# A six-stage decoder kernel: weight splitting and the bias sum moved into self-attention, experts with a second gelu and pieced weights, a mixture stage with halved waits

## What was changed

Self-attention no longer has stages ahead of it: its first unit loads the weights into buffers that are not yet used, ScalarE makes the highs and VectorE the lows as the first products need them, and TensorE makes the bias products between two products of the first unit, VectorE summing them. In the experts, ScalarE runs the gelu twice, once into the plain hidden tile and once into its high part; the next expert's weights are split in four pieces, highs on ScalarE and lows on VectorE, one piece behind each output of the second half; the gathered rows are waited for by halves. In the mixture, accumulation and down product hand over halves of the output, the next gate product waits for the whole hidden tile instead of its low part, two steps of VectorE's work ahead are cut in two, and the loop body holds four tiles instead of two.

```diff
+        bias_ps = [t_ps, o_ps]
...
+        high = [w["qkv"][0][:, :, 1024 * n:1024 * n + 1024] for n in range(3)] + [w["o"][0][:, :, :]]
+        full = [probs[:, 2 * n:2 * n + 2, :, :].rearrange("p (c g) h k -> p c (g h k)", c=DC) for n in range(2)]
+        full += [vv[1][:, :, :], kT[1][:, :, :]]
+        low = [w["qkv"][1][:, :, 1024 * n:1024 * n + 1024] for n in range(3)] + [w["o"][1][:, :, :]]
+        def opening(U, r):
+            return U.i is None and U.r == r
...
+                def load(n):
+                    sp.dma_start(full[n], w_in[n].rearrange("(c p) n -> p c n", p=P)).then_inc(s_w[n], 16)
                 def emit(name, U):
                     u = U.u
                     if name == "LDX":
                         wait(sp, s_ln, U.nth(ago=2))
                         sp.dma_start(xs[u][:, :, :], token_rows(x_in, U.first(2), 2)).then_inc(s_x[u], 16)
+                        if opening(U, 0):
+                            sp.dma_start(ident, plain[0]).then_inc(s_id, 16)
+                            load(0)
+                            load(1)
+                        elif opening(U, 1):
+                            load(2)
+                            for t, src in enumerate(tables_in):
+                                sp.dma_start(table[ROWS * t:ROWS * t + ROWS, :], src).then_inc(s_tab, 16)
+                            for i in range(2):
+                                sp.dma_start(onehot[:, 64 * i:64 * i + 64, :], onehot_in[:, 64 * i:64 * i + 64, :]).then_inc(s_oh[i], 16)
+                            load(3)
+                            sp.dma_start(*plain[1]).then_inc(s_plain, 16)
...
+                def make_bias():
+                    pe.wait_ge(s_split, 5)
+                    for n in range(P // KB):
+                        if KB * n % 64 == 0:
+                            pe.wait_ge(s_oh[KB * n // 64], 16)
+                        wait(pe, s_bias, n - 1)
+                        for k in range(KB):
+                            mm = nc.tensor.matmul(bias_ps[n % 2][:, W3 * k:W3 * k + W3], onehot[:, KB * n + k, :],
+                                                  table_parts[:, :, :].rearrange("p n h -> p (n h)"), start=True, stop=True)
+                        mm.then_inc(s_bp, 1)
                 def emit(name, U):
                     u, k = U.u, name[0]
+                    if opening(U, 0):
+                        if name == "LNT":
+                            pe.wait_ge(s_id, 16)
+                        elif name in ("QP0", "QP4", "VP1", "WO0"):
+                            pe.wait_ge(s_wl[("QP0", "QP4", "VP1", "WO0").index(name)], 1)
+                        elif name == "VP0":
+                            make_bias()
...
+                def make_high(n):
+                    act.wait_ge(s_w[n], 16)
+                    nc.scalar.activation(high[n].bitcast(F32R), full[n], ACT.Copy).then_inc(s_wh[n], 1)
                 def emit(name, U):
                     u, k = U.u, name[0]
+                    if opening(U, 0) and name == "XH":
+                        make_high(0)
...
+                        if opening(U, 0):
+                            for n in range(1, 4):
+                                make_high(n)
...
+                def make_low(n):
+                    dve.wait_ge(s_wh[n], 1)
+                    nc.vector.tensor_tensor(low[n].bitcast(F32R), full[n], high[n], ALU.subtract).then_inc(s_wl[n], 1)
+                def make_bias():
+                    dve.wait_ge(s_tab, 16 * len(tables_in))
+                    left = table
+                    for n in range(3):
+                        nc.vector.tensor_copy(table_parts[:, n, :], left[:, :]).then_inc(s_split, 1)
+                        dve.wait_ge(s_split, 2 * n + 1)
+                        if n < 2:
+                            nc.vector.tensor_tensor(rest[n][:, :], left[:, :], table_parts[:, n, :], ALU.subtract).then_inc(s_split, 1)
+                            dve.wait_ge(s_split, 2 * n + 2)
+                            left = rest[n]
+                    for n in range(P // KB):
+                        dve.wait_ge(s_bp, n + 1)
+                        nc.vector.tensor_reduce(bias[:, :, KB * n:KB * n + KB].rearrange("p h k -> p k h"),
+                                                bias_ps[n % 2][:, 0:KB * W3].rearrange("p (k n h) -> p k h n", k=KB, n=3),
+                                                AX.X, ALU.add).then_inc(s_bias, 1)
+                    hold(s_bias, P // KB)
+                def copy_qk(c0, U):
+                    u = U.u
+                    wait(dve, s_qp[c0], U.nth())
+                    t, ch = divmod(2 * c0, 8)
+                    dst = (qT, kT)[t][u]
+                    nc.vector.tensor_copy(dst[:, ch:ch + 2, :].rearrange("p c t -> p (c t)"), m_ps[bank_of(f"QP{c0}", U)][:, :]).then_inc(s_qe[c0], 1)
                 def emit(name, U):
                     u, k = U.u, name[0]
+                    if opening(U, 0) and name == "X00":
+                        copy_qk(6, U)
+                        make_bias()
...
+                        if opening(U, 0):
+                            make_low(0)
+                            make_low(1)
...
+                        if opening(U, 0) and name == "QE6":
+                            return
+                        copy_qk(int(name[2]), U)
+                        if opening(U, 0) and name in ("QE1", "QE5"):
+                            make_low(2 if name == "QE1" else 3)
...
-        s_g = [sem(f"rows_gathered{u}") for u in range(2)]
+        s_g = [[sem(f"rows_gathered{u}_half{h}") for h in range(2)] for u in range(2)]
...
-                if k == 1 and half == 1 and nxt_expert:
-                    s.append(("SPW", 1 - u))
+                if half == 1 and nxt_expert:
+                    s.append(("SPW", 1 - u, k))
...
-        pre = [("GATHER", 0), ("LDW", 0), ("LDB", 0), ("SPW", 0), ("GT", 0, 0)]
+        pre = [("GATHER", 0), ("LDW", 0), ("LDB", 0), ("SPW", 0, 0), ("SPW", 0, 1), ("GT", 0, 0), ("SPW", 0, 2), ("SPW", 0, 3)]
...
+        def piece(n):
+            full, parts = ((full1, w1), (full2, w2))[n // 2]
+            rows = full.shape[1] // 2
+            at = slice(rows * (n % 2), rows * (n % 2) + rows)
+            return full[:, at, :], [[t[:, at, :] for t in parts[u]] for u in range(2)]
...
-                    elif k == "SPW":
-                        u = s[1]
-                        for n, (t, full) in enumerate(((w1, full1), (w2, full2))):
-                            pool.wait_ge(s_wh, wk.count(k, 0, 2) + (n + 1))
-                            nc.gpsimd.tensor_tensor(t[u][1][:, :, :].bitcast(F32R), full[:, :, :], t[u][0][:, :, :], ALU.subtract).then_inc(s_wl, 1)
...
-                        if half == 0:
-                            pe.wait_ge(s_g[u], 16 * NH * gathered(wk, u))
+                        pe.wait_ge(s_g[u][half], 16 * TC * gathered(wk, u))
...
-                                pe.wait_ge(s_wl, wk.count("EX", 0, 2))
+                                pe.wait_ge(s_wl, wk.count("EX", 0, 4))
...
-                        nc.scalar.activation(hidden[f % 2][:, :], hps[f % 4][:, 0:TC * P], ACT.Gelu_apprx_tanh,
-                                             bias=b1[u][:, f:f + 1]).then_inc(s_ha, 1)
+                        for to in (hidden[f % 2][:, :], hT[half][0][:, f, :].bitcast(F32R)):
+                            ins = nc.scalar.activation(to, hps[f % 4][:, 0:TC * P], ACT.Gelu_apprx_tanh, bias=b1[u][:, f:f + 1])
+                        ins.then_inc(s_ha, 1)
+                    elif k == "SPW":
+                        u, n = s[1:]
+                        if n == 0:
+                            act.wait_ge(s_w[u], 32 * loads_before(wk))
+                            wait(act, s_y, wk.count("Y", -1))
+                        full, parts = piece(n)
+                        nc.scalar.activation(parts[u][0].bitcast(F32R), full, ACT.Copy).then_inc(s_wh, 1)
...
-                        u = s[1]
-                        dve.wait_ge(s_w[u], 32 * loads_before(wk, u))
-                        for t, full in ((w1, full1), (w2, full2)):
-                            nc.vector.tensor_copy(t[u][0][:, :, :].bitcast(F32R), full[:, :, :]).then_inc(s_wh, 1)
+                        u, n = s[1:]
+                        dve.wait_ge(s_wh, wk.count(k, 1))
+                        full, parts = piece(n)
+                        nc.vector.tensor_tensor(parts[u][1].bitcast(F32R), full, parts[u][0], ALU.subtract).then_inc(s_wl, 1)
...
-                        nc.vector.tensor_copy(hT[half][0][:, f, :].bitcast(F32R), hidden[f % 2][:, :]).then_inc(s_hh, 1)
-                        dve.wait_ge(s_hh, wk.count(k, 1))
                         nc.vector.tensor_tensor(hT[half][1][:, f, :].bitcast(F32R), hidden[f % 2][:, :], hT[half][0][:, f, :],
                                                 ALU.subtract).then_inc(s_hc, 1)
...
-        AHEAD = ("LN1", "LNV", "LN2", "LN3", "XT", "XS", "RT", "RTS", "RTK", "RTC")
```

(107 more changed lines are left out.)

## The computation

```python
x = x + self_attention(layernorm(x), rel_bias, h_bias, v_bias)   # 16 heads of 64
x = x + cross_attention(layernorm(x), ctx, mask)                 # 16 heads of 16
# experts that choose their tokens: 8 experts, 1024 rows each
route_vals, routes = top_k(softmax(xf @ Ws + bs).T, N // E)
h = gelu(xf[routes] @ W1 + b1)
x = x + scatter_add((h @ W2 + b2) * route_vals)
x = x + linear_attention(layernorm(x))
x = x + cross_attention(ctx, layernorm(x), mask)
# mixture: all 16 experts of 128 hidden on every token, kept for the best 8, and a shared one
y_e = (silu(xf @ w_gate[e]) * (xf @ w_up[e])) @ w_down[e]
x = x + sum_e(combine[:, e] * y_e) + shared(xf)                  # xf = layernorm(x)
```

## Where the time went without the edit

| what | value |
|---|---|
| profiled execution | 4593.21 us, span 4591.5 us |
| mean granted TensorE clock | 0.962 of full speed |
| busy share PE / DVE / ACT / POOL | 92% / 69% / 48% / 32% |
| TensorE's granted clock in the 40 slices, tenths | 9999999999899999856999898999999999999999 |
| subtraction of 128x512 values on VectorE (moe_hT_lo) | 693 ns |
| share of the chain that ended last: PE, DVE, ACT | 11%, 10%, 3% |

### One profiled run, no edit

The page is one execution under the profiler, slowest core; times in us unless marked ns, Lnnn a source line. Parts: engine busy times, 40 slices in busy tenths (PEclk is TensorE's granted clock), DMA queues, the critical chain, the costliest instruction groups (busy, mean ns, idle before and its releaser), DMA issues. The chain is left out here.

```text
span 4591.5 us, 113404 instructions
## 1 busy us (share of the span) xinstructions
PE 4222.2 (92%) x39304; PEld 3742.3 (82%) x39304; DVE 3167.4 (69%) x11561; ACT 2183.4 (48%) x5455; POOL 1483.6 (32%) x1514
## 2 busy tenths in 40 slices
PE   4999999999799999747999797999899999999999
PEld 4999999999688888636888696888788888888887
DVE  4555555554488888765777576999867767777776
ACT  2665566656466667401222354888643332323232
POOL 2222222222255555403654234888730000000000
PEclk9999999999899999856999898999999999999999
DMA  2000000000122222102332221222210000000000
GB/s 77 22 22 26 21 21 21 24 24 19 38 73 64 74 68 70 44 0 80 86 81 50 68 78 61 81 78 79 82 57 10 19 10 20 10 20 10 11 15 10
DMA packets 190319, 197.78 MB, mean 43 GB/s; under 512 B 18304, under 2 KB 180496, under 8 KB 189968
## 3 DMA queue, kind: packets, MB, share of 16 engines
q1 hardware_dynamic: 172912, 160.84, 11.5%
q0 software_dynamic: 17152, 33.57, 3.2%
HBM read 135.62 MB, written 58.72 MB: 42 GB/s over the span
## 5 line engine op out<-in xcount | busy, mean ns | idle before, releaser
L423 POOL TENSOR_TENSOR xattn_prob<-xattn_prob,xattn_nmax 128x512 f32<-128x512 f32 x512 | 533.6, 1053 | 334.8 <-DVE xattn_nmax L625 331.3
L625 DVE CUSTOM_DVE_ANT_0 xattn_prob<-xattn_s,xattn_maskadd 128x128 f32<-128x128 f32 x2048 | 454.7, 284 | 46.2 <-PE xattn_s L486 38.9
L586 ACT ACTIVATE xattn_probT<-xattn_t 128x512 f32<-128x512 f32 x512 | 306.0, 598 | 241.8 <-PE xattn_t L506 238.4
L2197 ACT ACTIVATE moe_hT<-moe_h 128x512 fp32r<-128x512 f32 x272 | 171.9, 632 | 495.4 <-DVE moe_h L2284 495.4
L936 ACT ACTIVATE attn_prob<-attn_prob,attn_nmax 128x128 f32<-128x128 f32 x1024 | 397.1, 397 | 17.8 <-DVE attn_nmax L976 17.8
L2299 DVE SCALAR_TENSOR_TENSOR moe_acc<-moe_d,moe_comb,moe_acc 128x256 f32<-128x256 f32 x960 | 397.0, 477 | 0.0
L834 POOL TENSOR_TENSOR attn_prob<-attn_prob,attn_rinv 128x512 f32<-128x512 f32 x256 | 259.7, 1040 | 402.1 <-DVE attn_rinv L982 402.1
L2157 PE MATMUL moe_d<-moe_wdown_high,moe_hT 128*128 128x256 f32 x1088 | 314.2, 289 | 32.1 <-DVE moe_acc L2299 30.0
L506 PE MATMUL xattn_t<-ident,xattn_prob 128*128 128x128 f32 x2048 | 327.8, 283 | 5.0 <-ACT xattn_probT L586 4.6
L572 ACT ACTIVATE xattn_prob<-xattn_prob 128x512 f32<-128x512 f32 x512 | 322.1, 629 | 8.8 <-POOL xattn_prob L423 8.8
L2286 DVE TENSOR_TENSOR moe_hT_lo<-moe_h,moe_hT 128x512 fp32r<-128x512 f32 x272 | 188.4, 693 | 189.9 <-ACT moe_hT L2197 189.9
(11 more groups left out here) (349 smaller groups left out, 13303.3 us busy)
## 6 DMA issues: line engine op xcount, KB each, us to landing
xattn_cs<-ctx SPq DMA_DIRECT2D x64, 256.0 KB, 3.3
x_after_xattn<-xattn_xout SPq DMA_DIRECT2D x128, 128.0 KB, 2.3
expert_w_full<-L_ffn_W SPq DMA_DIRECT2D x16, 1024.0 KB, 6.3
attn_xs<-x SPq DMA_DIRECT2D x32, 256.0 KB, 2.7
attn_xres<-x SPq DMA_DIRECT2D x64, 128.0 KB, 2.1
x_after_attn<-attn_xout SPq DMA_DIRECT2D x64, 128.0 KB, 1.7
xattn_xs<-x_after_attn SPq DMA_DIRECT2D x32, 256.0 KB, 2.7
xattn_maskraw<-mask_Bx1xSxS_ik SPq DMA_DIRECT2D x64, 128.0 KB, 2.2
```

The costliest lines, as they stand in the source:

```text
L423: nc.gpsimd.tensor_tensor(prob[g][:, hs, :], prob[g][:, hs, :], nmax[g][:, hs].unsqueeze(2).to_broadcast([P, 4, P]), ALU.subtract).then_in ...
L586: nc.scalar.activation(probT[g % 2][h][:, :, :].rearrange("p h q -> p (h q)"), t_ps[:, :], ACT.Copy).then_inc(s_ptc, 1)
L625: nc.vector.tensor_tensor_reduce(out=prob[g][:, head, :], in0=s_ps[g % 2][head // 4][:, P * (head % 4):P * (head % 4) + P], in1=maskadd[u] ...
```

## Forecast, written ahead of the run

Nothing overlaps ahead of self-attention; in experts and mixture TensorE is nearly always busy, so only its real waits can be won. 4596 - 43 - 15 - 25 = 4513 us, 8 in 10 between 4487 and 4543.

## On the chip

Run time went down by 1.8%.

The changed kernel takes 4513.48 us (median of 4, 4511.76 to 4514.43) against 4595.86 us: a ratio of 0.9821, 95% interval 0.9804 to 0.9838.

What follows compares the result with a forecast made beforehand.

Steps and rivals of the forecast that it cites:

- 43 us from the opening: Ahead of self-attention: loads, splits and first unit run together, 54 us earlier less the bias pass and 2 us, -43 us.
- 15 from the experts: Expert stage: 33.5 us of TensorE waits fall away less 16 us of new waits at handovers, counted as -15 us.
- 25 from the mixture: Mixture stage: down products wait less for the accumulation because half-waits release them earlier, -25 us.
- The first query product: Opening: needs only its weight's load, high copy and low subtraction; near 13 us instead of 67, 54 us earlier.
- a late one-hot half: Opening: 2 us kept for a half of the one-hot table that lands late, set against the gain.
- the wait for low hidden values: Experts: TensorE's 11.0 us of waits fall away, as the low parts leave GpSimd and the activation writes the high part.
- the new pause at seven handovers: Experts: last weight piece stands behind the last output on VectorE; 2.3 us at each of seven handovers, 16 us.
- the wait for gathered rows: Experts: a third or so of TensorE's 16.7 us of waits for gathered rows falls away.
- the old waits for low weights: Experts: TensorE's 17.0 us of waits in 8 fall away, as the low parts leave GpSimd.
- the danger: Experts: handover pauses drop TensorE's clock; some 100 us at half speed adds 100 us, ending near 4613 us; slower 0.03.
- The accumulation waits: Mixture: down products waited 30.0 us in 61 pieces; half-waits release them about 0.8 us earlier, taken as -25 us.
- The loop that returns half as often: Mixture: the loop returns half as often after the change; named in the prediction but not priced.

## Review

### Why the sum came right though its three terms did not

The prediction forecast 4513 us as the sum of three terms: 43 us from the opening, 15 from the experts, 25 from the mixture. The kernel took 4513.48 us, 82.4 us less. The direction and the mechanisms were right in the main; each size was off, and that the sum came within 1 us of the measured time is luck, since the errors cancelled: in the two traces the opening gave 9 us less than forecast and the experts 5 less, stages that the change does not touch took 5 us longer, and the mixture gave 15 more. The main cause of the gain is the mixture stage, which shrank by 40.0 us from 1274.5 to 1234.5 us; with that stage alone put back, the kernel took 4555.5 us, 42.0 us more. With the opening alone put back it took 30.1 us more; the 10.3 us that these two leave of the 82.4 agree with the 10.2 us that the expert stage lost in the trace, though that stage was not put back alone.

1. **Opening: forecast 43 us, measured 34.2.** The first query product was put near 13 us and started at 12.95 instead of 66.99: 54.0 us earlier, as forecast. The failed step is what was set against it: 11 us, for the bias pass of 9.1 us and 2 us for a late one-hot half. By the next value product the moved pass had cost 16.2 us. The one-hot table was not late, and the pass took 8.4 us of TensorE (39.81 to 48.24 us). But from the first query product to that pass TensorE needed 26.9 us instead of 22.5; three waits of 0.7, 1.7 and 0.8 us for copies that stood behind the weight splits make 3.2 of these 4.4 us. And behind the pass it stood 3.4 us for a value copy that ScalarE had queued behind exponentials that themselves waited for the bias. So the next value product started only 37.8 us earlier (89.45 to 51.67). The granted clock was 0.83 during the pass and 0.68 in the 11 us behind it, after 1.00 in the 7 us ahead of it. By the end of the stage 34.2 us were left; the last 2 us of this are not traced to an instruction. With the opening put back alone, the stage ended 34.0 us later and the kernel took 4543.5 us. With the value copy moved ahead, the wait went on to the next copy (2.2 us) and the stage ended 1.2 us earlier, within the 1.7 us by which that point differs among runs with the same opening.

2. **Experts: forecast 15 us, measured 10.2.** That the wait for low hidden values (11.0 us) would go was right. So was the new pause at seven handovers: 2.3 us forecast, 2.04 to 2.32 us in the timeline, 15.2 us in all. The step that failed is the wait for gathered rows, of which 5.5 us were to go and 0.9 went (16.7 to 15.8 us), for a reason that no run shows; and of the old waits for low weights, all of which were to go, the first one stayed, at 4.0 us. Over the stage, the three waits came to 44.7 us before and 35.0 after.

3. **The pause's second price was told as the danger, and left out of the sum.** The prediction named a lower granted clock at the handovers as the way to end slower. The clock did fall, but at four of the seven handovers only and for some 3.5 us each (to 0.82 and 0.87 of full speed in the 11 us around one of them), and not for 100 us. With the last weight piece split one output earlier, the seven pauses went, the waits fell by 15.2 us, TensorE's busy time by 8.4 us and the kernel took 4487.2 us. The stage became 23.4 us shorter, so a pause of 2.2 us had cost 3.3 on average. It did not upset the term, since the stage before the change had its own pauses, a lower clock (0.79 to 0.85 over 8 us) at four of its seven handovers too, and the same busy time (386.0 against 385.7 us). The Trainium skill's page "TensorE: Matmul & The Clock Gate" says under "HAM oscillation — how this bites in real kernels" that a wait which recurs can throttle the array each time, so that the next work starts at half rate. The trace agrees in part: the products came 0.43 instead of 0.23 us apart, but only from 0.3 to 1.5 us behind the pause, and behind three of the seven pauses not at all.

4. **Mixture: forecast 25 us, measured 40.0.** The accumulation waits fell by 22.0 us, close to the forecast. Two terms were missing. The loop that returns half as often was named and not priced: with the body of two tiles put back, the kernel took 4530.8 us, 17.3 us more, and the trace showed 15.9 us of issue at five returns against 4.2 us at two, and 4.9 us more of busy time. The other is what a pause costs beside its row, since matmuls overlap and the listed idle time begins only at the modelled end of the one before (0.28 us, where the next would start after 0.12): with waits for the whole accumulation, the stage was 20.3 us longer and the kernel took 4531.35 us, of which 10.1 us are in the wait rows and 9.4 us in TensorE's busy time. How the gain splits among the edits of the stage stays open. The lengths of the two put-backs add up to 36.8 of the 42.8 us that the stage grew when it was put back whole (1234.5 to 1277.3 us), but their rows do not add up: the whole stage put back has 23.3 us more of accumulation waits, 8.4 of issue and 10.9 of busy time, the two together 9.9, 12.5 and 14.3. So the 6 us between 36.8 and 42.8 are not the worth of the finer pieces of VectorE's work ahead and of the earlier release of the gate product: these were not run alone, and 13 us of accumulation waits that neither put-back brought back may be theirs.

The wait rows of the mixture alone account for 30.3 of its 40.0 us (22.0 of accumulation waits and 8.3 of issue). With the busy time, which fell by 8.9 us for the same 6914 matmuls, it is 39.2.

### What to carry to other kernels

Price a pause of TensorE at more than its row: here a listed 10.1 us of waits came with 9.4 us more of busy time for the same matmuls, and a pause of 2.2 us cost 3.3 us on average (23.4 us for seven) with lost overlap and, at four of the seven, a lower clock. Count loop returns as a term of their own when the body is large and every engine is in it: three fewer returns were worth 16 to 17 us beside the other edits, as much as the half waits. Do not add up what single put-backs cost: in the mixture their wait, issue and busy rows did not sum to those of the whole stage. When in-line work is moved into another stage, read the queue order of every engine behind it: a copy queued behind work that waits for the moved part stops TensorE although it is itself free to go.

### What the runs showed of the hardware

A loop return of the mixture cost TensorE 1.9 to 2.7 us of issue in most rows and 3.0 and 3.7 us in two, with the same matmuls on either side, and up to 1.0 us again some 3 us later. The Trainium skill's page "Runtime: NRT & Kernel Launch" says under "Instruction fetch mechanics" that a taken branch to a target outside the instructions held near the engine has to fetch them first. The trace agrees as far as it goes: its DMA queues for instructions moved three packets of 16 KB and five of 8 KB from 3820 to 3830 us, around one return of the change, and three and two in the 50 us before that. Which engine a packet was for, and that the pause ended with it, the rows do not show, so the cause stays open here.

TensorE's granted clock fell behind four of seven pauses of 2.04 to 2.32 us in the experts, and during the bias pass, where it worked in short bursts of eight small matmuls with listed idle times of 0.2 to 0.5 us before every second one: 0.83 from 40 to 49 us and 0.68 from 49 to 60 us. Of two pauses listed with 2.21 us it fell to 0.72 behind one and stayed at 1.00 behind the other. Behind a loop return with an issue row of 2.68 us it stayed at 1.00 in one run, and behind one of 2.13 us it was 0.79 and 0.93 in another, so the length of the pause alone did not tell.

A granted clock of 1.00 in the rows was no proof of full pace at the start of the kernel: in the 9 us behind the first query product of the change (8 us in the kernel before) products of 256 columns came 0.21 us apart and later 0.12, with 1.00 listed for both stretches.
